# One gathered tile per group fetched row by row through SyncE and ScalarE, in two of three groups

## The edit

The last tile (31) of the groups in ring slots 0 and 1 is no longer gathered by Pool. Its 128 rows are copied by 128 single transfers of 528 bytes, whose source address comes from a register: SyncE issues 88 of them and ScalarE 40, after loading the ids from `ints_sb` into registers, eight at a time. The ids of that tile are laid out along one partition for this, which makes `ints_sb` 128 columns wider (257 to 385 of 4 bytes). SyncE issues its transfers right behind the loads of the group. ScalarE issues its own for group s+2 ahead of its work on group s+1.

```diff
+SRC_ROW = P + 4 * GT + 1
+NI = SRC_ROW + P
+BY_SP = 88
+LOADS = 8
...
+        def fetch_rows(eng, engine, r, first, last, done):
+
+            for c in range(first, last, LOADS):
+                _, nodes = nc.values_load_multi_w_load_instructions(
+                    ints_sb[0:1, r, SRC_ROW + c:SRC_ROW + c + LOADS], engines=(engine,), min_val=0, max_val=N - 1,
+                    skip_runtime_bounds_check_because="ids of nodes, which the indirect gathers take unchecked too")
+                for k, node in enumerate(nodes):
+                    eng.dma_start(rows[c + k:c + k + 1, r, GT - 1, :], table[bass.ds(node, 1), :]).then_inc(done, 16)
+
+        def by_hand(r, windows):
+
+            return r < 2 and windows == Q
...
                 sp.dma_start(ints_sb[:, r, :], ints[bass.ds(s, 1)].rearrange("a p c -> (a p) c")).then_inc(ints_ready[r], 16)
                 sp.dma_start(ee_sb[:, r, :], ee[bass.ds(s, 1)].rearrange("a p c -> (a p) c")).then_inc(ee_ready[r], 16)
+                if by_hand(r, windows):
+                    sp.wait_ge(table_out, 16 * NG)
+                    sp.wait_ge(o_out, 16)
+                    sp.wait_ge(ints_ready[r], it * 16 + 16)
+                    sp.sem_inc(passed_sp, 1)
+                    fetch_rows(sp, mybir.EngineType.SP, r, 0, BY_SP, row_by_sp[r])
...
-                    for j in range(q * QT, q * QT + QT):
+                    for j in range(q * QT, q * QT + QT - (q == Q - 1 and by_hand(r, windows))):
...
+            def fetch(it, r, windows):
+
+                if by_hand(r, windows):
+                    act.wait_ge(ints_ready[r], it * 16 + 16)
+                    act.sem_inc(passed_act, 1)
+                    fetch_rows(act, mybir.EngineType.Activation, r, BY_SP, P, row_by_act[r])
+
+            act.wait_ge(table_out, 16 * NG)
+            act.wait_ge(o_out, 16)
+            fetch(0, 0, Q)
             scale_ids(0, 0, 0)
             exps(0, 0, Q)
+            fetch(0, 1, Q)
 
             def group(it, r, windows, after, after2):
+                fetch(it + (r + 2) // RING, (r + 2) % RING, after2)
                 if after:
...
                 dve.wait_ge(projected, n + 1)
-                dve.wait_ge(gathered[r][q], it * 16 * QT + 16 * QT)
+                mine = QT
+                if q == Q - 1 and r < 2:
+                    mine = QT - 1
+                    dve.wait_ge(row_by_sp[r], (it + 1) * 16 * BY_SP)
+                    dve.wait_ge(row_by_act[r], (it + 1) * 16 * (P - BY_SP))
+                dve.wait_ge(gathered[r][q], (it + 1) * 16 * mine)
```

More of the change, by code:

```diff
@@ L53 @@
 BOUNDS = slice(P + 2 * GT, P + 4 * GT + 1)
-NI = P + 4 * GT + 1
+SRC_ROW = P + 4 * GT + 1
+NI = SRC_ROW + P
+BY_SP = 88
+LOADS = 8
 NB = 2 * GT + 1
@@ L163, in build @@
         passed_pool = sem("passed_pool")
+        passed_sp = sem("passed_sp")
+        passed_act = sem("passed_act")
         std_done = sem("std_done")
@@ L181, in build @@
         ee_ready = [sem(f"ee_ready{r}") for r in range(RING)]
+        row_by_sp = [sem(f"row_by_sp{r}") for r in range(2)]
+        row_by_act = [sem(f"row_by_act{r}") for r in range(2)]
         gathered = [[sem(f"gathered{r}_{q}") for q in range(Q)] for r in range(RING)]
@@ L878, in start_group @@
                     add_windows(s - 1, (r - 1) % RING, Q - 2, Q)
-                node = dve.value_load(ints_sb[0:1, r, NI - 1:NI], min_val=0, max_val=LEAD_DST)
+                node = dve.value_load(ints_sb[0:1, r, SRC_ROW - 1:SRC_ROW], min_val=0, max_val=LEAD_DST)
                 dve.wait_ge(decay_done, s + 1)
@@ L991 @@
         np.broadcast_to(bounds[:, None, :], (NS, P, NB)),
+        np.broadcast_to(src_t[:, GT - 1:GT, :], (NS, P, P)),
     ], axis=2)
```

## The computation

```python
h = relu(layernorm(x))
xe = concat([h[src], edge_attr], axis=1)                 # 206250 x 192
x_proj = (xe @ W_proj.T + b).reshape(-1, 4, 32)
e = sum(x_proj * attn_vec, axis=-1)                      # one logit per edge and head
ex = exp(e - segment_max(e, dst)[dst])
alpha = ex / segment_sum(ex, dst)[dst]
h_neigh = segment_sum(x_proj * alpha, dst)
out = x + layernorm(relu((h_neigh + h) @ W_out.T + b_out)) * gamma + beta
```

## The kernel as it stood

| | |
|---|---|
| time, median of 3 | 2194.51 us |
| profiled execution | 2195.13 us, span 2193.0 us |
| Pool busy | 1585.5 us (72%) |
| PE busy | 1542.1 us (70%) |
| VectorE busy | 1369.5 us (62%) |
| ScalarE busy | 143.5 us (7%) |
| mean granted TensorE clock | 0.524 of full speed |
| DMA queue of Pool (q0) | 51584 packets, 109.05 MB, 22.6% of 16 engines |
| DMA queue of SyncE (q1) | 29384 packets, 70.75 MB, 9.1% of 16 engines |

### One profiled run, no edit

One profiled execution on the slowest core, in us unless ns is written; L12 is line 12 of the kernel. 1 busy time (PEld: TensorE's weight loads), 2 busy tenths in 40 slices (PEclk: granted clock), 3 DMA queues, 4 the chain that ended last, 5 costly groups with the idle time before them and its releaser, 6 DMA issues.

```text
span 2193.0 us, 29823 instructions
## 1 busy us (share of the span) xinstructions
PE 1542.1 (70%) x7457; PEld 1284.7 (59%) x7457; DVE 1369.5 (62%) x4558; ACT 143.5 (7%) x424; POOL 1585.5 (72%) x1672
## 2 busy tenths in 40 slices
PE   4477677677776776776777767767767777677663
PEld 3366566566665665665666656656656666566552
DVE  5366566666666665666666666656666666666566
ACT  5200000000000000000000000000000000000005
POOL 2677777777777777777777777777777777777715
PEclk9655555555555555555555555555555555555557
DMA  4523333333333333333333333333333333333312
GB/s 115 178 59 94 77 98 75 76 98 75 76 98 76 86 87 76 97 76 75 98 76 76 97 76 87 86 77 97 76 76 97 76 76 97 75 93 81 76 68 59
DMA packets 83343, 187.36 MB, mean 85 GB/s; under 512 B 28470, under 2 KB 49288, under 8 KB 76392
## 3 DMA queue, kind: packets, MB, share of 16 engines
q0 software_dynamic: 51584, 109.05, 22.6%
q1 hardware_dynamic: 29384, 70.75, 9.1%
q10 hardware_dynamic: 2208, 6.10, 0.9%
HBM read 175.95 MB, written 9.72 MB: 85 GB/s over the span
## 4 chain that ended last, share of the span: by engine, by line
POOL 69%; issue 24%; DVE 2%; PE 2%; ACT 1%; ACTq 1%; DMA 1%; DVEq 0%; POOLq 0%; SPq 0%
POOL rows L373 69%; ACT h_ring L433 0%; DVE stats L698 0%; PE ps_c L625 0%; PE ps_a L519 0%; ACTq L415 0%; PE ps_d L527 0%; PE ps_a L648 0%; DVE sx L768 0%; DVE acc L783 0%; DVE mv L701 0%; PE ps_b L527 0%; DMA rows<-acc 0%; POOL acc L399 0%; DMA ints_sb<-ints_in 0%
## 5 line engine op out<-in xcount | busy, mean ns | idle before, releaser
L373 POOL DMA_INDIRECT rows<-table,ints_sb x1612 | 1531.8, 950 | 498.0 <-issue 498.0
L625 PE MATMUL ps_c<-sx,rows 128*128 128x80 f32 x3224 | 802.5, 431 | 249.9 <-DVE sx_sum L774 249.9
L625 PEld LDWEIGHTS ps_c<-sx,rows 128*128 128x128 f32 x3224 | 717.7, 328 | 359.7 <-DVE sx_sum L774 281.6
L753 DVE TENSOR_TENSOR rows<-rows,ps_a 128x528 f32<-128x528 f32 x403 | 281.6, 699 | 405.9 <-DMA rows<-table,ints_sb 392.6
L554 PE MATMUL ps_a<-w_edge,ee_sb 64*128 64x132 f32 x3224 | 502.9, 463 | 17.8 <-DVE rows L753 16.9
L554 PEld LDWEIGHTS ps_a<-w_edge,ee_sb 64*128 64x128 f32 x3224 | 380.1, 321 | 107.0 <-issue 52.9
L783 DVE TENSOR_TENSOR acc<-acc,ps_c 32x40 f32 x1612 | 310.3, 192 | 125.1 <-DVE acc L783 70.4
L774 DVE TENSOR_REDUCE sx_sum<-sx 128x80 f32<-128x320 f32 x403 | 278.8, 692 | 13.9
L768 DVE TENSOR_TENSOR sx<-one_hot,ps_d 128x320 f32<-128x320 bf16 x403 | 195.0, 484 | 97.7 <-issue 62.6
L567 PE MATMUL ps_b<-ident,logit 128*128 128x128 f32 x51 | 24.2, 474 | 238.3 <-ACT logit L464 238.3
L631 PE MATMUL ps_c<-sx_sum,ones 128*128 128x160 f32 x404 | 165.6, 514 | 0.0
(11 more groups left out here) (98 smaller groups left out, 652.2 us busy)
## 6 DMA issues: line engine op xcount, KB each, us to landing
ee_sb<-ee_in SPq DMA_DIRECT2D x51, 1024.0 KB, 5.5
rows<-table,ints_sb POOLq DMA_INDIRECT x1612, 2.6
ints_sb<-ints_in SPq DMA_DIRECT2D x51, 128.5 KB, 2.1
table<-rows SPq DMA_DIRECT2D x12, 264.0 KB, 2.8
o_dram<-rows ACTq DMA_DIRECT2D x1, 3136.0 KB, 10.5
rows<-o_dram SPq DMA_DIRECT2D x1, 3136.0 KB, 11.9
out<-x_sb SPq DMA_DIRECT2D x12, 256.0 KB
x_sb<-x_in SPq DMA_DIRECT2D x1, 512.0 KB, 4.6
```

The source lines that it names most:

```text
L373: pool.indirect_dma_start(out=rows[:, r, j, :], out_offset=None, in_=table, in_offset=bass.IndirectOffsetOnAxis(ap=ints_sb[:, r, SRC_COLS. ...
L625: nc.tensor.matmul(ps_c[:, bank, first:first + H * WIN], rows[:, r, q * QT + j, 0:D], sx[:, k, j, :, :].rearrange("p h n -> p (h n)"), sta ...
L753: v.tensor_tensor(g, g, ps_a[:, q % 2, :, 0:2 * ROW], ALU.add).then_inc(added, 1)
```

## Timing with the edit

The kernel now needs 30.5% more time.

The kernel got slower: 2863.11 us (median of 4 runs, 2857.06 to 2864.84) beside 2193.19 us before, a ratio of 1.305 (95% interval 1.302 to 1.307). The forecast was 2186 us.

A forecast was written before the change was run, and what follows sets the result against it. The prediction took Pool to bound the kernel over the whole edge loop: 42.5 us saved on Pool's gathers less 35 us lost at the start, net 8 us saved, gave 2186 us, range 2160 to 2330.

The forecast's parts named there:

- What Pool is spared: Pool's gathers in the edge loop: one tile of 1.25 us less in 34 groups, 42.5 us saved.
- ScalarE's part: ScalarE's 40 rows (21 us) may delay one group's exponentials by about 10 us, which VectorE can catch up.
- The slack that the prediction counted on: VectorE's waits on the gathers, from which it can catch up a delay of about 10 us; their size wasn't given.
- SyncE's part: SyncE's 88 rows per fetch, 46 us: two fetches and 23 us make 115, fitting Pool's 117.5 us per three groups.
- the 7 and 15 us: SyncE's loads and landings, about 7 us, and 15 us from Pool's last tile being added until a slot may load.
- share of a register load: Part of SyncE's row cost, put with a slightly shorter transfer at 0.52 us a row; not sized by itself.
- the prediction's formula: SyncE's cycle in the loop: two fetches plus 23 us, 115 us, must fit in three Pool groups, 117.5 us.
- The way to the other side: SyncE's row costs 0.57 us, fetch 50 us, cycle 123 us: 88 us lost, about 2280 us; chance of slower overall 0.39.
- The start: Before the loop settles, Pool stalls 29 us for the second ids and some 6 us for the third: 35 us lost.

## Looking back

### Why the prediction was wrong

**What Pool is spared: right.** The prediction took 34 tiles of 1.25 us off Pool's chain, 42.5 us. With the tiles left out and nothing in their place the kernel took 2148.4 us beside 2192.3 us: 43.9 us. Neither VectorE nor TensorE became the limit first.

**ScalarE's part: the step that failed, and the main cause.** The prediction said that ScalarE's 40 rows, 21 us, might delay one group's exponentials by some 10 us, which VectorE would catch up. It looked at the last thing that ScalarE does in a group and missed the first: the scaling of the next group's ids, half a microsecond of work that VectorE waits for a few operations into each group. The change puts the fetch ahead of it. VectorE then stands 29.6 us in 33 groups, 977 us in all. The slack that the prediction counted on, VectorE's waits on the gathers, was 392.6 us in all before the change, 23 us of a cycle of three groups, while the two stalls of a cycle take 60 us: 120.4 - 23 + 60 = 157 us, and a cycle measured 157.8 us. With only these two pieces of ScalarE's program swapped the kernel fell from 2863 to 2658 us; with all of SyncE's rows left out and ScalarE's order kept it was still 2765 us, 572 us above before. The two limits overlap: taking one away uncovers the other, so what their removal gives back doesn't add up to the loss.

**SyncE's part: right mechanism, row mis-sized, and the second step that failed.** The prediction said that in a cycle two fetches of length F and 23 us beside them must fit in Pool's 117.5 us (the 7 and 15 us that it names make 22), and put a row at 0.52 us, so F = 46 us: it just fits. A fetch took 59.9 us from its first register load on, 0.68 us a row. The 0.52 us came from two ordinary loads of SyncE that start that far apart. A row with its address arithmetic took less, 0.44 us, but the "share of a register load" was not small: eight ids take 1.93 us to load, 0.24 us each, 21 us of a fetch. With one load per fetch, and the address arithmetic left out behind the first eight rows, a row took 0.35 us. By the prediction's formula, 2 x 59.9 + 23 = 143 us; with ScalarE's rows left out the cycle was 144.5 us and the kernel took 2649 us. So this term alone, sized rightly, would have said clearly slower: 25 us more than Pool's 117.5 us in 16 cycles is 400 us, which puts the time above the range, although not by as much as was measured. A load's duration could have been read from the trace before the change: VectorE's loads of a single id take 0.304 us there.

**The way to the other side.** The prediction named SyncE's row cost as the way in which it could end slower, at 0.57 us and 2280 us. The direction and the kind of limit were right for SyncE, but 0.57 was too low beside 0.68, and ScalarE's order wasn't in it. The prediction names no other way behind the upper bound of its range, 2330 us.

**The start: right in kind.** The prediction said that Pool would wait 29 us for the second ids and 6 us for the third, since SyncE waits for a store before its first fetch. With F at 59.9 us the waits were 44.2 and 24.3 us. With ScalarE scaling first and one register load per fetch only the wait for the second ids is left, 18.2 us, which is most of the 22.8 us between that kernel (2171.2 us) and the one in which nobody fetches the tile (2148.4 us).

**The main cause**, stated by itself: in two of three groups ScalarE issues its 40 register-addressed transfers, 27 us with their register loads, ahead of a short operation that VectorE needs early in every group; VectorE waits 977 us for it, and this sets the cycle of 157.8 us. With ScalarE's rows alone the kernel is 572 us slower than before. Close behind it SyncE needs 60 us for 88 rows, a third of it register loads, and its rows alone hold a cycle at 144.5 us against the 120.4 us of before and cost 457 us. With both out of the way (scaling first, registers loaded once per fetch) the same number of transfers, 4352, is hidden in the loop and the kernel takes 2171.2 us, 0.93% less than before; that kernel reuses eight ids and most of their addresses, so it shows where the time went and is not a way to have it.

### What to carry to other kernels

Before work is put on an engine that looks idle (here 7% busy), list everything that it does for others in a period and the earliest moment at which each is needed. A busy share says how much room there is, not where; in an engine that executes in order, a long stretch must stand behind every short operation that someone needs before its end.

A transfer whose address comes from a register is priced as transfer plus arithmetic plus one register load, each read from a row (here 0.35 + 0.09 + 0.24 = 0.68 us on SyncE); times the count, that must fit in the period of the loop, with what waits behind it in the same queue (here the ids on which Pool starts). The Trainium skill, page "Perfetto Trace Analysis", section "What \"DMA-bound\" means", names the sequencer that issues transfers as a limit of its own; the trace of the kernel in which ScalarE scales the ids ahead of its rows agrees, with 63% of the chain on SyncE's sequencer.

### What the hardware showed unexpectedly

- A single-row transfer of 528 bytes occupied the issuing sequencer for 0.237 us, where a load to 128 partitions occupied it for 0.33 to 0.37 us in the same trace.
- With the address of each row computed from its register, rows followed each other every 0.44 us on SyncE and 0.43 us on ScalarE. Where the addresses were computed only for the first eight rows of a fetch it was 0.35 us on both (88 in 30.5 us, 40 in 14 us). The arithmetic itself is recorded as 0.037 us.
- Loading eight values from SBUF into registers took 1.93 us on SyncE and 2.04 us on ScalarE, one value 0.304 us on VectorE.
- Both sequencers issuing at once hardly disturbed each other: SyncE's 88 rows took 57.97 us with ScalarE's 40 beside them for the first 25 us, and 57.99 us where ScalarE's rows were left out.
